# Mixture-of-experts stage: software pipeline over expert pairs, one step deep in place of three

## The edit

Three stages stood one, two and three steps behind `rows`; now the h transpose and the down product stand one step behind, and `gate_up` works on the pair whose rows were turned in the same step. ScalarE's and VectorE's orders follow. FIRST, the number of pairs whose weights lie in the arena ahead of the stage, stays 5. At the end of a layer one step drains the pipeline in place of three.

```diff
-BEHIND = 3
-FIRST = RING - BEHIND
+BEHIND = 1
+FIRST = 5
...
-                pair_steps(act.Fori, layer, ((0, rows), (1, gate), (2, hidden)))
+                pair_steps(act.Fori, layer, ((0, rows), (1, hidden), (0, gate)))
...
-                pair_steps(pe.Fori, layer, ((0, rows), (1, gate_up), (2, hidden), (3, down)))
+                pair_steps(pe.Fori, layer, ((0, rows), (1, hidden), (0, gate_up), (1, down)))
...
-                pair_steps(dve.Fori, layer, ((1, hidden), (3, rows_out)))
+                pair_steps(dve.Fori, layer, ((0, hidden), (1, rows_out)))
```

## What the kernel has to compute

```python
x = x + attn_a(_layernorm(x))      # RWKV mixer
x = x + ffn(_layernorm(x))         # experts, layer 0
x = x + attn_b(_layernorm(x))      # retention
x = x + ffn(_layernorm(x))         # experts, layer 1

# ffn: 64 experts, top 6 of each token, at most CAP = 48 rows of an expert, H = 256, F = 96
buf = jnp.zeros((E, CAP + 1, H), x.dtype).at[se, slot].set(x[tok])[:, :CAP]
h = jax.nn.silu(jnp.einsum('ech,ehf->ecf', buf, w_gate)) * jnp.einsum('ech,ehf->ecf', buf, w_up)
out = jnp.einsum('ecf,efh->ech', h, w_down)
gathered = out[se, jnp.minimum(pos, CAP - 1)] * valid.astype(x.dtype)[:, None]
y = jax.ops.segment_sum(gathered * w, tok, num_segments=Tn)
```

## Baseline

| | |
|---|---|
| median of 3 runs | 782.84 us (779.79 to 786.04) |
| the profiled execution | 780.15 us, span 778.3 us |
| PE busy | 646.2 us (83%) |
| VectorE busy | 458.1 us (59%) |
| ScalarE busy | 298.5 us (38%) |
| GpSimd busy | 249.8 us (32%) |
| scatters, line 500 | 64, 95.1 us busy, 1486 ns each |
| gathers, line 494 | 64, 64.5 us busy, 1007 ns each |
| gate and up, line 994 (ring weights) | 304 matmuls, 48.8 us, 462 ns each |
| hidden rows, line 1488 | 128, 40.1 us, 313 ns each |

### Its profile

How to read it: one execution, slowest core, us unless ns; L and a number is a source line. 1 busy time by engine, 2 the same in 40 slices (tenths; PEclk the granted TensorE clock), 3 DMA queues, 4 the chain that set the end, 5 groups by cost and what they waited for, 6 DMA issues and landing times.

```text
span 778.3 us, 11220 instructions
## 1 busy us (share of the span) xinstructions
PE 646.2 (83%) x3188; PEld 406.6 (52%) x3188; DVE 458.1 (59%) x1454; ACT 298.5 (38%) x817; POOL 249.8 (32%) x194
## 2 busy tenths in 40 slices
PE   2779999999998798997299999999998679889800
PEld 1335846747577543443147657567677664334300
DVE  5352788888867552345363657977947864233316
ACT  1436265164335442231034357265464544232200
POOL 0102012002002467786141402222212227777720
PEclk9979999999999895579599999999999999575755
DMA  9993010100179838844595011310000984884469
GB/s 312 368 306 108 18 38 34 54 1 34 55 268 354 251 84 216 204 61 55 136 297 152 1 55 36 107 54 34 28 28 19 382 259 106 214 215 58 62 203 356
DMA packets 68366, 109.36 MB, mean 141 GB/s; under 512 B 7368, under 2 KB 46775, under 8 KB 67808
## 3 DMA queue, kind: packets, MB, share of 16 engines
q1 hardware_dynamic: 51392, 88.11, 34.4%
q0 software_dynamic: 11264, 12.31, 10.3%
q10 hardware_dynamic: 5664, 8.39, 3.0%
HBM read 77.35 MB, written 35.65 MB: 145 GB/s over the span
## 4 chain that ended last, share of the span: by engine, by line
PE 47%; DVE 19%; DMA 11%; issue 8%; DVEq 6%; ACT 4%; POOL 3%; ACTq 0%; POOLq 0%; SPq 0%
PE bank L838 11%; PE bank L830 9%; PE bank L1020 6%; PE bank L994 5%; DMA acc<-arena,dst_ring 5%; PE bank L1010 3%; PE bank L1132 3%; DMA arena<-zrows,src_ring 3%; DVE firsts L1305 3%; DMA arena<-acc 3%; PE bank L983 2%; DVEq L1309 2%; POOL arena L494 2%; PE bank L1128 2%; PE bank L1002 1%
## 5 line engine op out<-in xcount | busy, mean ns | idle before, releaser
L838 PE MATMUL bank<-wregion,arena 128*128 128x256 f32 x512 | 114.8, 384 | 3.3 <-DVE arena L1389 2.2
L830 PE MATMUL bank<-arena,wregion 128*128 128x512 f32 x224 | 103.7, 618 | 7.3 <-DVE arena L1206 4.4
L838 PEld LDWEIGHTS bank<-wregion,arena 128*128 128x128 f32 x512 | 98.0, 192 | 20.5 <-issue 3.3
L500 POOL DMA_INDIRECT acc<-arena,dst_ring x64 | 95.1, 1486 | 33.3 <-issue 18.1
L1488 DVE SCALAR_TENSOR_TENSOR arena<-arena,bank 64x96 f32<-64x96 f32 x128 | 40.1, 313 | 110.8 <-ACT arena L705 101.7
L1020 PE MATMUL bank<-wregion,arena 128*128 128x512 f32 x192 | 88.2, 606 | 1.8 <-ACT arena L718 1.4
L494 POOL DMA_INDIRECT arena<-zrows,src_ring x64 | 64.5, 1007 | 36.5 <-issue 22.0
L830 PEld LDWEIGHTS bank<-arena,wregion 128*128 128x128 f32 x224 | 43.3, 198 | 60.3 <-issue 48.9
L1020 PEld LDWEIGHTS bank<-wregion,arena 128*128 128x128 f32 x192 | 35.8, 194 | 42.0 <-issue 35.7
L561 POOL TENSOR_TENSOR arena<-arena 128x512 f32<-128x512 f32 x16 | 21.0, 1312 | 107.4 <-ACT arena L784 107.4
L700 ACT ACTIVATE arena<-bank 128x256 f32<-128x256 f32 x64 | 24.5, 383 | 73.2 <-PE bank L983 73.2
(11 more groups left out here) (194 smaller groups left out, 1135.0 us busy)
## 6 DMA issues: line engine op xcount, KB each, us to landing
wgu_ring<-w_gu SPq DMA_DIRECT2D x38, 384.0 KB, 4.1
arena<-w_gu SPq DMA_DIRECT2D x26, 384.0 KB, 8.2
acc<-zero SPq DMA_DIRECT2D x4, 2304.0 KB, 17.0
arena<-acc SPq DMA_DIRECT2D x18, 512.0 KB, 7.3
wdn_ring<-w_down SPq DMA_DIRECT2D x38, 192.0 KB, 5.7
zrows<-zW SPq DMA_DIRECT2D x8, 640.0 KB, 3.8
arena<-w_down SPq DMA_DIRECT2D x26, 192.0 KB, 4.9
acc<-ybuf SPq DMA_DIRECT2D x8, 512.0 KB, 3.0
```

The lines of the kernel that those rows point to most:

```text
L500: pool.indirect_dma_start(a[:, :], bass.IndirectOffsetOnAxis(ap=dst_ring[0:USED, k:k + 1], axis=0), slot_out[0:USED, k, :], None, bounds_c ...
L830: last = pe.matmul(bank[:, dst + m, :], w[:, kb, at + m * P:at + (m + 1) * P], src[:, kb, :], start=(kb == 0), stop=(kb == KB - 1))
L838: last = pe.matmul(bank[:, dst + s // 2, (s % 2) * D:(s % 2 + 1) * D], lhs(s, kb), w[:, kb, :], start=(kb == 0), stop=(kb == blocks_in - 1))
```

## Forecast, written ahead of the run

The prediction took GpSimd, at 3.11 us a pair, to bound the expert stages. Filling gave 782.8 - 2 x 1.5 = 780, and perhaps 0.5 us from fewer starved scatters gave 779.5 us, range 775 to 785.

## Measured

The kernel now needs 1.3% more time.

The changed kernel takes 792.87 us (791.31 to 794.0), the kernel before 782.24 us beside it: a ratio of 1.013, 95% interval 1.0085 to 1.0176, slower by about 10.6 us. The profiled execution of the changed kernel took 794.0 us with a span of 792.2 us, 13.9 us above the span before.

The account below looks back on a forecast made before the run.

Parts of the forecast that it names:

- GpSimd's gather and scatter of 3.11 us a pair: In the two expert stages, GpSimd's work for 32 pairs sets the end, about 93 us a layer, unchanged by the change.
- sizes for a step of TensorE: In the expert stages, about 3.65 us at the lower clock; 2.4 to 2.6 us at full clock in place of 2.0.
- a stall of 0.1 us: Allowance per TensorE step for gate_up needing the copy of the row transposes, with only the 0.45 us h transpose between.
- The h transpose, said to wait hardly at all for VectorE: In each TensorE step, roughly 1.5 us of other work covers the 1.2 us VectorE needs to finish the hidden rows.
- a limit by TensorE at the lower clock: Expert stages: 0.4 us stalls, 3.9 us steps for 20 pairs, 3 to 8 us lost, 788 us; slower by over 1%: 0.06.
- TensorE runs ahead until the gathers stop it: In the expert stages, TensorE's outputs then come after one step in place of three; perhaps 0.5 us from fewer starved scatters.
- The filling: At each expert stage's start, two pairs' rows and gate_ups fewer before the first down product: about 1.5 us gained per layer.

## Review

### Why the prediction was wrong

**The main cause.** In the changed kernel TensorE ran about the first 20 pairs of layer 0 at the lower of its two clock levels, at 3.59 us a pair, where GpSimd needs 3.11 us. GpSimd, which sets the end of the expert stage, waited 7.6 us in front of its gathers in layer 0 and 2.4 us in layer 1; before it waited there not at all. Its stage in layer 0 took 97.3 us from the first scatter to the last, where it was 92.0. With unused transposes put into TensorE's holes in every step (0.35 us each, in which it waits for ScalarE's copy of the rows just turned), the clock was 1.00 over the first 40 us of the scatters, this wait fell to 0.3 us and none, and the loss to 0.52% (784.21 us beside 779.95 us) from 1.3% (792.87 us beside 782.24 us). With the rows turned one step ahead of their gate_up again, and no work added, it was 784.32 us beside the same 779.95 us, with a wait of 0.1 us in layer 0. This accounts for about 6 of the 10.6 us; the rest is open, as said below. In an execution where only the first step was filled, one layer had the full clock and 3.12 us a pair, the other the lower one and up to 3.98 us, with the same instructions.

**Step by step.** The prediction said that GpSimd's gather and scatter of 3.11 us a pair bound the stage. That was right for the kernel before. Its sizes for a step of TensorE (the work between one gate_up and the next) came out: 3.65 us at the lower clock (measured 3.59) and 2.4 to 2.6 us at the full one (2.41, as between the gate_ups at 689.11 and 691.52 us in layer 1). The first is in part luck: it was 3.54 us and a stall of 0.1 us, and it measured 3.24 us and a stall of 0.35 us. The h transpose, said to wait hardly at all for VectorE, did not wait at the lower clock but for the first pair, and waited 0.52 us in a step at the full one, 26.4 us in all; that cost nothing, as 2.41 us is below 3.11. The prediction also weighed a limit by TensorE at the lower clock, as the way to 788 us, but only with steps of 3.9 us and with 3 to 8 us lost. That does not follow from its own figures: 20 pairs at 3.9 us against 3.11 us come to 15.8 us, less whatever TensorE is ahead.

**The step that failed** is "TensorE runs ahead until the gathers stop it, and from there its outputs now come after one step in place of three, so GpSimd starves less". The prediction's own 3.65 us for a step at the lower clock lay above 3.11, and its sum put that at nothing. The prediction took the clock of the kernel before as given. In the kernel before, the trace shows the clock at 1.00 from 276 to 290 us, with steps of 2.0 us. In that stretch TensorE put about four pairs between itself and GpSimd, until the gathers stopped it for 2.71 us; there, at 293 us, its clock fell, and it was 0.50 from 300 to 340 us. The 3.54 us a pair that it needed then are also above 3.11, and they cost nothing, because they ate up the pairs in stock. The changed kernel never had that stock. A step of 3.54 or 3.59 us makes little difference; what counts is whether a fast stretch comes first. In place of starving less, GpSimd waited 7.6 and 2.4 us ahead of its gathers, and its scatters, for which the prediction took off 0.5 us, waited 14.9 us in the two layers where it was 13.9.

**Why the clock stayed down.** The new order turns the rows of a pair and multiplies them in the same step, so TensorE stands for 0.35 us ahead of each gate_up until ScalarE has copied the rows. The prediction allowed 0.1 us for it and saw only its length. With the rows turned one step ahead again, and the h transpose and down product left where the change put them, the clock was 1.00 from the first pairs on and the wait ahead of the gathers 0.1 us in layer 0 (784.32 us in all). So it is this part of the change that leaves the clock down at the start, not the shorter distance between gate_up, h transpose and down product. The Trainium skill, page "TensorE: Matmul & The Clock Gate", Part 1, says that "the default state is throttled, and activity releases the throttle"; the trace agrees at the start of layer 0, where both kernels stand at 0.50 from 270 us, after a pause, and the one without the holes rises at 276 us, the other at 344 us. It does not agree from 300 to 340 us of the kernel before, where 40.00 us of unbroken busy time did not raise the clock from 0.50; the measurement decides. Holes alone do not force the low level: a three-deep pipeline with the same wait in each step had a mean granted clock of 0.96 in layer 0 and 1.00 in layer 1 over the 17 us after its first scatter, and its clock rose in both layers right behind steps with a hole of 0.35 us. In layer 1 of the changed kernel it rose at 679 us behind such steps, too. The low level of the start lasted longest in kernels with the hole: 74 and 27 us in the changed kernel, 54 us in layer 1 with the first step filled alone, against at most 10 us where the later steps had none. What ends it in a given stage is not shown. With the first step filled alone nine runs lay between 782.65 and 794.03 us, and their mean granted clock between 0.867 and 0.909, but the slower ones were not those with the lower clock, so it is not shown that the clock makes the difference between these runs.

**The filling.** The prediction gave 1.5 us in each layer for the first output coming sooner. From the first gather to the first scatter it was 15.90 and 13.95 us before, and 14.71 and 14.45 us after: 1.2 us won in layer 0, 0.5 us lost in layer 1. Part of that is the clock again: with the holes of every step filled it was 13.91 and 13.78 us. The chain of the first pair has to pass VectorE, and that did not start sooner, as the timeline of the changed kernel shows at the start of layer 0:

```profile
273.12 0.64 DVE L1488 SCALAR_TENSOR_TENSOR arena<-arena,bank 64x96 f32<-64x96 f32 x2 [8.40 <-DMA acc<-sh_halves]
...
273.90 0.42 PE L1002 MATMUL bank<-ident_s,arena 128*96 128x128 f32 x1 [1.87 <-DVE arena L1488]
```

The first hidden rows wait for the store of the shared expert to land. They started at 272.97 us in the kernel before, when nothing was waiting for them in the first step; now TensorE stands for them for 1.87 us.

**What stays open.** Of the loss of about 10.6 us, 4 to 5 us remain at the median in all three kernels whose clock came up: with the holes of every step filled 784.21 us, with the rows turned a step ahead 784.32 us (both beside 779.95 us), with every step but the first filled 785.4 us (beside 780.44 us). With the rows turned a step ahead five of ten runs lay below 782.5 us and five above 786, so its median stands between two groups, and the lower one has lost at most 2.5 us. In layer 1 of the changed kernel, at the full clock, scatters were held up by scatters that landed late, while the DMA engines were busy throughout (a share of 1.05 and 1.07 in the second and third line):

```profile
674.00:684.00 10.00, 8.31 (x52) 4.48 (x48) 3.83 (x12) 2.88 (x10) 7.48 (x6) 0.73 0.84 225
684.00:694.00 10.00, 7.76 (x63) 4.50 (x65) 4.79 (x17) 3.63 (x12) 6.49 (x5) 1.00 1.05 265
694.00:704.00 10.00, 7.90 (x67) 4.72 (x68) 4.16 (x12) 3.91 (x13) 5.99 (x5) 1.00 1.07 263
```

```profile
701.20 1.49 POOL L500 DMA_INDIRECT acc<-arena,dst_ring  x1 [2.95 <-DMA acc<-arena,dst_ring]
...
708.91 1.49 POOL L500 DMA_INDIRECT acc<-arena,dst_ring  x1 [1.81 <-DMA acc<-arena,dst_ring]
```

The slowest landing of a scatter was 8.0 us where it was 6.4, and 6.9, 7.9 and 8.9 us in the three kernels whose clock came up, in the order named above. The weight loads follow the down products, so they would come in a longer burst when TensorE can run further ahead; that is argued and was not isolated. Another 3.1 us of the profiled execution lie between the last scatter of layer 0 and the first gather of layer 1 (268.2 us for 265.1). In the chain of waits the first piece of TensorE's products there, eight matmuls of line 1020, took 6.58 us for 5.28, with a granted clock of 0.75 from 392 to 400 us where the kernel before had 1.00. It is not undone with the holes: with every step filled this stretch between the stages was still 2.8 us longer than before, and the same eight matmuls took 6.53 us. Why was not tried.

### What to carry to other kernels

A pipeline's depth also buys unbroken work on TensorE: before you shorten it, look which wait would open a hole in every step, and keep the operation that needs another engine's copy one step ahead, as the row transposes here (784.32 us in place of 792.87, each beside the kernel before at 779.95 and 782.24). Where a slower engine sets the end, read when the feeding engine is faster and when it is slower than it; here 40 us of a feeder below the pace were free, because a fast stretch had come first and left a stock. And read the clock of every stretch as something that the change can move, not as a property of the stage: here the step length was forecast to 0.06 us, in part by luck, and the time was missed by 13 us.

### What the runs showed of the hardware

A busy share says little without the clock. In the kernel before, 45 matmuls filled 10.00 of 10.00 us at 0.50 (300 to 310 us); in the one with the rows a step ahead, 46 took 5.37 of 10.00 us at 1.00 (310 to 320 us). The stretch that looks full had the low clock and the half-empty one the full clock, and each kept its level: in the kernel before for 40 us, from 300 to 340 us, without a hole in the busy time. A step of the changed kernel at the full clock had a longer hole than one at the lower clock, 0.52 us of 2.41 ahead of the h transpose against 0.35 us of 3.59, and the clock stayed at 1.00 from 680 to 710 us:

```profile
691.30 0.29 PE L1002 MATMUL bank<-ident_s,arena 128*96 128x128 f32 x1 [0.52 <-DVE arena L1488]
```

The same instructions got either level. In one execution with the first step filled, layer 0 had 1.00 and layer 1 had 0.50 in the 30 us after their first scatter; the nine runs of that kernel spread over 11 us, the ten of the kernel with all its steps filled over 5 us (783.26 to 788.48), the 21 of the kernel before beside them over 9 us (777.35 to 786.42).
